# Graph phase: the gate in front of the mix on TensorE, the logits copy in front of the mixed copy on ScalarE

## What was changed

In TensorE's body the gate of group `two` is issued before the mix of group `nxt`. In ScalarE's body the copy of the logits moves from the head of the next body to a place before the copy of the mixed tokens, in the body of the gate itself. The call in `join` that it replaces there is dropped.

```diff
@@ TensorE, body @@
                 if one:
                     x2_transposes(one)
+                if two:
+                    gate(two)
                 if nxt:
                     mix(nxt)
-                if two:
-                    gate(two)
@@ ScalarE, body @@
                 nxt, cur, one, two, three = (group(k, c + d) for d in (1, 0, -1, -2, -3))
-                if three:
-                    logits_copy(three)
                 if nxt and not two:
                     adj_copy(nxt)
...
                 if one:
                     x2_copy(one)
+                if two:
+                    logits_copy(two)
                 if nxt:
                     mixed_copy(nxt)
@@ ScalarE, join @@
             def join(g30, g31, q0, q1):
 
-                logits_copy(g30)
                 gelu(g31, 0)
```

## The program it belongs to

```python
x = x + gnn(layernorm(x), adj)      # 128 graphs of 128 tokens, 128 features
x = x + ffn(layernorm(x))
# gnn: d = sum(adj, -1) ** -0.5;  relu((adj * d_i * d_j) @ (x @ W.T + b))
# ffn: H = gelu(x @ W1 + b1)                  # 128 -> 512, exact GELU
#      probs = softmax(H @ Wg + bg)           # 8 experts
#      e = argmax(probs);  out = probs[e] * (H @ Wd[e] + bd[e])
```

## Baseline

| what | value |
|---|---|
| time, median of 3 | 494.99 us (494.91 to 496.01) |
| the profiled execution, its own time | 495.37 us |
| its span | 493.5 us |
| TensorE matmul busy | 478.3 us, 97% |
| TensorE weight loads busy | 399.2 us, 81% |
| VectorE busy | 420.6 us, 85% |
| ScalarE busy | 342.3 us, 69% |
| GpSimd busy | 361.1 us, 73% |
| mean granted TensorE clock | 0.998 of full speed |

### One profiled run, no edit

The page is one execution under the profiler, slowest core; times in us unless marked ns, Lnnn a source line. Parts: engine busy times, 40 slices in busy tenths (PEclk is TensorE's granted clock), DMA queues, the critical chain, the costliest instruction groups (busy, mean ns, idle before and its releaser), DMA issues.

```text
span 493.5 us, 14633 instructions
## 1 busy us (share of the span) xinstructions
PE 478.3 (97%) x3400; PEld 399.2 (81%) x3401; DVE 420.6 (85%) x1953; ACT 342.3 (69%) x725; POOL 361.1 (73%) x408
## 2 busy tenths in 40 slices
PE   6899999999999999999989999999999999999995
PEld 6777877777777777787658999999999999999995
DVE  5999999999999999999958887777777777777773
ACT  2588988988998898898766555555555555555551
POOL 3535877887887878787877777787877865665666
PEclk9999999999999999999999999999999999999999
DMA  8449244244234234201244443333333322322111
GB/s 218 115 128 258 85 116 119 72 114 120 69 111 120 78 102 121 79 23 34 76 117 108 101 104 93 96 91 102 112 106 100 89 80 83 83 80 76 46 43 32
DMA packets 68808, 48.15 MB, mean 98 GB/s; under 512 B 8963, under 2 KB 64391, under 8 KB 68752
## 3 DMA queue, kind: packets, MB, share of 16 engines
q1 hardware_dynamic: 58832, 29.66, 24.4%
q0 software_dynamic: 8416, 17.52, 10.2%
q10 hardware_dynamic: 1504, 0.35, 0.4%
HBM read 29.35 MB, written 18.60 MB: 97 GB/s over the span
## 4 chain that ended last, share of the span: by engine, by line
PE 47%; POOL 35%; issue 13%; DVE 2%; DMA 1%; ACT 0%; SPq 0%; POOLq 0%; ACTq 0%; DVEq 0%
POOL table L464 18%; POOL pow_out L443 10%; PE ps_h L652 6%; PE ps_h L654 6%; PE ps_h L653 6%; PE ps_a L666 6%; PE ps_f L666 6%; PE ps_u L666 6%; PE ps_g L666 6%; POOL rows L448 6%; PE ps_x L641 3%; DMA adj_in<-in_adj_dram 1%; POOL rows L455 1%; POOL out_dram L494 1%; POOLq L289 0%
## 5 line engine op out<-in xcount | busy, mean ns | idle before, releaser
L494 POOL DMA_INDIRECT out_dram<-result,token x135 | 134.0, 993 | 38.6 <-issue 31.3
L826 ACT ACTIVATE hidden_q<-ps_h,b_col 128x512 f32<-128x512 f32 (+1 forms) x136 | 92.9, 683 | 87.0 <-PE ps_h L654 86.2
L464 POOL DMA_INDIRECT table<-rows,index x128 | 126.1, 985 | 35.0 <-issue 35.0
L779 ACT ACTIVATE hidden<-ps_h,b_col 128x512 f32<-128x512 f32 x128 | 84.9, 689 | 3.6 <-PE ps_h L567 3.6
L652 PE MATMUL ps_h<-yhat_hi,w_hi 128*128 128x512 f32 (+1 forms) x136 | 64.7, 475 | 0.3 <-ACT hidden_q L826 0.3
L565 PE MATMUL ps_h<-x2hat_hi,w_hi 128*128 128x512 f32 x128 | 59.4, 464 | 1.7 <-issue 0.8
L443 POOL TENSOR_TENSOR pow_out<-pow_in,minus_half 128x8 f32<-128x8 f32 x32 | 52.7, 1648 | 9.7 <-DVE pow_in L1026 9.7
L448 POOL TENSOR_TENSOR rows<-pow_in,minus_half 128x4 f32<-128x4 f32 x32 | 33.3, 1042 | 32.4 <-DVE pow_in L1026 32.4
L654 PE MATMUL ps_h<-yhat_hi,w_lo 128*128 128x512 f32 (+1 forms) x136 | 53.4, 393 | 0.0
L653 PE MATMUL ps_h<-yhat_lo,w_hi 128*128 128x512 f32 (+1 forms) x136 | 53.1, 391 | 0.0
L566 PE MATMUL ps_h<-x2hat_lo,w_hi 128*128 128x512 f32 x128 | 50.6, 395 | 0.0
(11 more groups left out here) (145 smaller groups left out, 1187.2 us busy)
## 6 DMA issues: line engine op xcount, KB each, us to landing
rows_b<-table SPq DMA_DIRECT2D x135, 69.5 KB
x_in<-in_x_dram SPq DMA_DIRECT2D x32, 256.0 KB, 3.3
adj_in<-in_adj_dram SPq DMA_DIRECT2D x32, 256.0 KB, 3.7
out_dram<-result,token POOLq DMA_INDIRECT x135, 2.3
wd_sb<-in_L_ffn_Wd_dram SPq DMA_DIRECT2D x4, 512.0 KB, 8.2
table<-rows,index POOLq DMA_INDIRECT x128, 2.9
table<-filler SPq DMA_DIRECT2D x9, 69.5 KB
bd_all<-in_L_ffn_bd_dram SPq DMA_DIRECT2D x1, 512.0 KB, 7.1
```

The costliest lines, as they stand in the source:

```text
L464: pool.indirect_dma_start(table, bass.IndirectOffsetOnAxis(ap=index[:, n % UR, t:t + 1], axis=0), rows[:, n % UR, t], None).then_inc(scatt ...
L494: pool.indirect_dma_start(out_rows, bass.IndirectOffsetOnAxis(ap=token[:, q.slot, t:t + 1], axis=0), result[:, q.slot, t], None, bounds_ch ...
L779: act.activation(hidden[:, c], ps_h[c % 2][:], ACT.Gelu, bias=b1_col[:, c:c + 1]).then_inc(h_sb, 1)
L826: act.activation(hidden_q[:, q.slot2, c, q.cols], ps_h[c % 2][:, q.cols], ACT.Gelu, bias=b1_col[:, c:c + 1]).then_inc(bh_sb, 1)
```

## Expected

The prediction took TensorE to bound the graph phase; waits at gate (0.3 to 0.4 us) and linear (about 0.28) made about 0.6 us a group, over 29 groups 17 us on 495: 512 us, range 502 to 519.

## On the chip

Change in run time: +3.6%.

| what | before | after |
|---|---|---|
| time, median | 495.35 us (494.91 to 496.01, 4 runs) | 513.24 us (512.88 to 513.49, 4 runs) |
| ratio | | 1.036, 95% interval 1.0345 to 1.0374 |
| the profiled execution, its own time | 495.37 us | 513.43 us |
| its span | 493.5 us | 511.3 us |

The kernel became 17.9 us slower. The expert phase did not change: its first hidden matmul starts at 255.8 us before and 273.6 after, its last hidden chunk at 483.4 and 501.2, each 17.8 us later. All of the loss lies in the graph phase.

A forecast was written before the change was run, and what follows sets the result against it.

The forecast's parts named there:

- TensorE sets the pace and nothing waits that the new order could free: Graph phase: TensorE's matmul row is always busy; ScalarE's 0.44 us idle a group before the logits copy holds up nobody.
- A group takes 7.41 us: Graph phase, TensorE: 7.41 us from one group's first hidden matmul to the next, with matmuls starting back to back.
- 0.3 to 0.4 us of stall at the gate: TensorE at the gate, each group: reached at 155.73, fourth GELU ends at 156.05, plus 0.06 us wake-up, less lost pipelining.
- The subtraction of up to 0.1 us: At the gate: up to 0.1 us of pipelining a different operation would lose there anyway, taken off the stall.
- 0.28 us at the linear: TensorE at the linear, each group: mixed tokens' copy ready about 0.28 us after the linear's weight load could have begun.
- The stall at the gate doesn't heal, as ScalarE's chain hangs on the linear: Graph phase: ScalarE's chain from ReLU to fourth GELU hangs on the linear's end, so it moves along with TensorE.
- The logits copy fits under the mix: ScalarE, each group: the moved logits copy, 0.6 us, runs while TensorE does the mix.
- 29 groups: Graph phase: about 0.6 us a group over the 29 groups having both mix and gate, 17 us in all.
- The strongest way to the other side: Graph phase: earlier fourth GELU, waits overlapping slack, period 7.4 us, time 494.5 us; chance of within 0.3% was 0.08.

## Looking back

### Why the prediction was right

The forecast was 512 us in a range of 502 to 519, by two new waits of TensorE; the kernel took 513.24 us. The main cause of the slowdown is that TensorE, which sets the pace of the graph phase, now reaches the gate before ScalarE has finished the group's fourth GELU: the mix, which needs no GELU, no longer lies between. With the gate freed of that GELU alone the kernel took 501.6 us, 11.7 us less. The second cause is that the linear now follows the mix by one hidden chunk only and waits for ScalarE's copy of the mixed tokens. With the linear freed of that copy alone it took 506.4 us, 6.8 us less, and with both freed 495.7, against 495.2 before.

Point by point:

- *TensorE sets the pace and nothing waits that the new order could free.* Right. With both waits gone the group takes 7.29 us, what it took before, not less.
- *A group takes 7.41 us.* That was one group, and an unusual one: the mean is 7.29, and most take 7.27. The period itself was not in the sum, but the stall at the gate was read from the same group, and that cost accuracy, as the next point shows.
- *0.3 to 0.4 us of stall at the gate.* The mechanism is right, the size too small: the step from transposes to the next operation grew by 0.51 us. The forecast took the 0.32 us by which the fourth GELU ended after TensorE reached the place (155.73 to 156.05), added 0.06 for the wake-up and took up to 0.1 off. But in 22 of the 24 groups of the kernel before that start between 60 and 235 us, the GELU ends 0.46 us after TensorE reaches the place. The next group of that trace, TensorE's transposes and mix, then ScalarE's third and fourth GELU:

```profile
162.53 0.64 PE L554 MATMUL ps_x<-ident,x2hat 128*128 128x128 f32 x4
163.00 1.06 PE L537 MATMUL ps_f<-adj_t,xhat 128*128 128x128 f32 x8
```

```profile
162.18 1.28 ACT L779 ACTIVATE hidden<-ps_h,b_col 128x512 f32<-128x512 f32 x2
```

  The pair ends at 163.46, 0.46 us after the mix's start, and with the wake-up that makes 0.52, close to the measured 0.51. The subtraction of up to 0.1 us is the rest of the shortfall. A gate that waits starts 0.06 us after the GELU's end, and nothing is left to take off. Freed of that GELU, the gate started 0.57 us after the transposes, where the mix had started after 0.47. So of the 0.51 us, 0.42 go with the wait and 0.09 stay without it, even with the third GELU freed too.
- *0.28 us at the linear.* The mechanism is right and the size near, but by luck. Measured are 0.23 us: 0.12 from hidden chunk to linear, and 0.10 because the linear's first weight load is no longer hidden, so that the step to the logits takes 0.99 us, not 0.89. The rows of before give less than 0.28: the mixed copy ended 1.68 us after the mix's start (155.73 to 157.41), and the linear's weight load could begin 1.6 us after it, 1.0 to the hidden chunk and 0.6 from there, which leaves about 0.1 us. In the kernel after, the mixed copy did end 0.29 us after that load could have begun, but for two reasons that were not in the forecast: the copy ended 1.78 us after the mix's start and not 1.68, and the hidden chunk started 0.91 us after the mix and not 1.00. With 0.1 us in place of 0.28 the forecast's own sum would have given about 508 us.
- *What was left out.* The hidden chunk starts 0.91 us after the mix, where it started 1.00 us after the gate, a gain of 0.08 us. So the forecast had the gate about 0.15 us too low, the linear 0.05 too high and this gain at nothing. The errors nearly cancel: predicted about 0.6 us a group, measured 0.65. That the time came within 1.3 us is in part luck.
- *The stall at the gate doesn't heal, as ScalarE's chain hangs on the linear.* Right: when the linear was freed and started earlier, the step from transposes to gate stayed at 0.98 us. The whole chain had moved with it.
- *The logits copy fits under the mix.* Right. In one group of the kernel after, it ends at 160.88 and the mix's matmuls at 161.22. With the copy left at its old place, behind the mixed copy, and TensorE's order changed, the kernel was slower still, 514.9 us.
- *29 groups.* The measured 0.65 us over the 28 distances between the first 29 gates is 18.1 us; with 0.5 us from an earlier start and 0.2 us more at the end, 17.8.

The strongest way to the other side, that ScalarE would come to the fourth GELU earlier or the waits would fall into slack, had no room. ScalarE's order from ReLU to the fourth GELU is the same in both kernels, and its start is the linear's end.

How small the stall looks in the rows is worth a word. The gate's step grew by 0.51 us, the matmul row shows 0.34 us idle and its busy time fell by 2.5 us in 60, while groups took 9% longer. The Trainium skill, "Perfetto Trace Analysis", section "Tensor Engine Instruction (MATMUL, LD_WEIGHTS)", says that the end of a matmul in a trace is estimated and not observed; these rows fit that (in the kernel before the linear's matmuls last 1.05 us in the record, while the logits start 0.89 us after the linear). Starts gave the loss, busy shares did not.

### What to carry to other kernels

On an in-order engine that sets the pace, an operation that needs nothing new is worth its place between a result and its user: here the mix hid the end of a GELU chain and the gate hid the mixed copy, and swapping them lost both although no work was added. To price such a swap, take for each of the two when its last input is ready and when the engine would get there, from starts, and add what its user gets later. Read this from several periods: here one group showed 0.32 us where nearly all others showed 0.46. Where two engines' orders belong together, as TensorE's gate and mix with ScalarE's two copies, try both halves alone as well: here each alone cost about what the whole did (514.9 and 512.6 against 513.2 us), so neither half's cost could be had by subtraction.

### What the runs showed of the hardware

- Going over to the gate, whose matmuls fill 32 columns each, took TensorE 0.07 to 0.09 us longer than going over to another operation, at both places measured. Transposes to gate take 0.57 us with no wait and transposes to mix 0.47; mix to gate takes 0.99 and mix to hidden chunk 0.91. The weight load row shows where: the mix's first weights are loaded ahead, at 155.62 for a matmul at 155.73 in the kernel before. The gate's first load starts at the same moment as its matmul, and so does that of whatever follows the gate, after 0.84 us without a load. Before, then after:

```profile
155.62 0.97 PEld L537 LDWEIGHTS ps_f<-adj_t,xhat 128*128 128x128 f32 x8
156.72 0.16 PEld L577 LDWEIGHTS ps_g<-hidden,wg_sb 128*32 128x32 f32 x8
157.71 0.19 PEld L565 LDWEIGHTS ps_h<-x2hat_hi,w_hi 128*128 128x128 f32 x1 [0.84 <-issue]
```

```profile
159.06 0.16 PEld L577 LDWEIGHTS ps_g<-hidden,wg_sb 128*32 128x32 f32 x8 [0.58 <-ACT hidden L779]
160.06 0.97 PEld L537 LDWEIGHTS ps_f<-adj_t,xhat 128*128 128x128 f32 x8 [0.84 <-issue]
```

  The Trainium skill, "TensorE: Matmul & The Clock Gate", section "The mechanism", says that a weight load is pulled ahead of running matmuls if it goes to other rows of the array or to the background weight buffer. The mix's load behind the transposes, and the hidden chunk's behind each other, agree with it; the loads around the gate were not pulled ahead. No run isolated why.
- The linear paid twice when it had to wait for its stationary input, the mixed tokens: its start was late, and its first weight load was no longer hidden. Its step to the logits took 0.99 us in all five kernels where that load had waited, and 0.89 in the three where it had not.
- The releaser that the profile names is no proof of a wait: with the gate freed of two GELUs it still named a GELU for 0.17 us that no data held up.
